# Side jobs of a fused attention and ternary feed-forward kernel issued at three places of a unit, absolute sums finished four units earlier, PSUM copies in two sets on ScalarE

**Profiler page.** The page is one execution under the profiler, slowest core; times in us unless marked ns, Lnnn a source line. Parts: engine busy times, 40 slices in busy tenths (PEclk is TensorE's granted clock), DMA queues, the critical chain, the costliest instruction groups (busy, mean ns, idle before and its releaser), DMA issues.

```text
span 6021.2 us, 91377 instructions; the slowest of 8 cores (5983.0 to 6021.2 us)
## 1 busy us (share of the span) xinstructions
PE 5561.4 (92%) x35772; PEld 3488.0 (58%) x35772; DVE 2612.2 (43%) x3776; ACT 1167.1 (19%) x1452; POOL 292.6 (5%) x484
## 2 busy tenths in 40 slices
PE   5999999999979976639999999999999999999999
PEld 2544444444434655316856866865865875874874
DVE  6032232488979567473422422422432431431441
ACT  5333444322211311101100100100110110110110
POOL 0110000011101111110000000000000000000000
PEclk9999999999989988769999999999999999999999
DMA  8899778698898775775455456456356447347455
GB/s 282 263 302 293 262 264 277 239 312 305 297 305 297 252 253 201 256 242 178 153 185 189 157 183 196 154 180 205 148 172 208 153 173 212 148 177 208 151 183 173
DMA packets 305399, 1322.75 MB, mean 220 GB/s; under 512 B 29200, under 2 KB 78352, under 8 KB 250704
## 3 DMA queue, kind: packets, MB, share of 16 engines
q1 hardware_dynamic: 218128, 845.26, 42.0%
q0 software_dynamic: 68416, 438.07, 21.7%
q10 hardware_dynamic: 18432, 33.56, 1.6%
HBM read 1155.56 MB, written 161.22 MB: 219 GB/s over the span
## 4 chain that ended last, share of the span: by engine, by line
PE 72%; DVE 13%; DMA 8%; issue 3%; SPq 2%; DVEq 0%; ACT 0%; POOL 0%; ACTq 0%; POOLq 0%
PE psB L612 17%; PE psA L612 17%; PE psA L486 7%; PE psA L651 7%; PE psB L651 7%; DVE sto L739 4%; PE psB L486 4%; PE psB L675 3%; PE psA L675 3%; DMA wt<-s_w 3%; PE psA L528 3%; DVE slow L724 2%; DMA sr<-w_b 2%; SPq L365 2%; DVE stats L694 2%
## 5 line engine op out<-in xcount | busy, mean ns | idle before, releaser
L612 PE MATMUL psA<-X,wt 128*128 128x256 f16 x9856 | 1107.6, 275 | 64.1 <-DVE u L902 59.1
L612 PE MATMUL psB<-X,wt 128*128 128x256 f16 x9856 | 1105.0, 274 | 52.2 <-DVE u L902 43.8
L612 PEld LDWEIGHTS psA<-X,wt 128*128 128x128 fp8e4 x9856 | 971.8, 99 | 187.2 <-issue 65.9
L612 PEld LDWEIGHTS psB<-X,wt 128*128 128x128 fp8e4 x9856 | 970.4, 99 | 172.7 <-issue 54.4
L486 PE MATMUL psA<-xnT,wr 128*128 128x512 f16 x4096 | 910.5, 384 | 67.3 <-DMA wr<-s_wqkv 52.1
L486 PEld LDWEIGHTS psA<-xnT,wr 128*128 128x128 bf16 x4096 | 403.6, 99 | 565.9 <-issue 94.8
L651 PE MATMUL psA<-wt,hidA 128*128 128x512 fp8e4 x1408 | 537.8, 382 | 102.7 <-DMA wt<-s_w 61.7
L651 PE MATMUL psB<-wt,hidA 128*128 128x512 fp8e4 x1408 | 537.7, 382 | 0.0
L651 PE MATMUL psA<-wt,hidB 128*128 128x512 fp8e4 x1056 | 406.4, 385 | 71.0 <-DMA wt<-s_w 71.0
L486 PE MATMUL psB<-xnT,wr 128*128 128x512 f16 x2048 | 454.7, 380 | 0.8 <-DVE kvb L861 0.8
L651 PE MATMUL psB<-wt,hidB 128*128 128x512 fp8e4 x1056 | 406.3, 385 | 0.0
(11 more groups left out here) (128 smaller groups left out, 4592.5 us busy)
## 6 DMA issues: line engine op xcount, KB each, us to landing
wt<-s_w SPq DMA_DIRECT2D x352, 896.0 KB, 6.3
sr<-w_b POOLq DMA_DIRECT2D x264, 1024.0 KB, 9.5
wt<-s_w SPq DMA_DIRECT2D x224, 704.0 KB, 5.9
wr<-s_wqkv SPq DMA_DIRECT2D x192, 512.0 KB, 8.8
wtb<-s_wo SPq DMA_DIRECT2D x64, 768.0 KB, 4.7
s_w<-sto POOLq DMA_DIRECT2D x44, 896.0 KB, 7.2
xf<-xin SPq DMA_DIRECT2D x32, 1024.0 KB, 14.4
xr<-xin SPq DMA_DIRECT2D x128, 256.0 KB, 7.8
```

What stands on the lines that cost most here:

```text
L612: ins = q.matmul(bank(4 * h + b)[:, m * 256:(m + 1) * 256], wt[units[m] % WT][:, pa * 1024 + d * 128:pa * 1024 + (d + 1) * 128], X[:, pb * ...
```

**Starting point.**

- profiled execution, its own time: 6023.1 us
- its span on the slowest core (core 3): 6021.2 us
- spans of all cores: 5983.0 to 6021.2 us
- busy: TensorE matmul: 5561.4 us (92%)
- busy: VectorE: 2612.2 us (43%)
- busy: ScalarE: 1167.1 us (19%)
- DMA, mean rate: 220 GB/s

**Computes.**

```python
xn = layernorm(x)                                    # (4, 8192, 2048), no affine part
# attention part
q, k, v = xn @ Wq.T, xn @ Wk.T, xn @ Wv.T            # 2048 x 2048 each
kvt = cumsum(k * v, axis=seq) * sqrt(2048) / 8192
attn = (q * kvt) @ Wo.T
# feed-forward part, h = 5632
quantize = lambda w: clip(round(w / (mean(abs(w)) + 1e-8)), -1, 1)
x1, x2 = xn @ quantize(w1).T, xn @ quantize(w2).T    # w1, w2: (5632, 2048)
ffn = (sigmoid(x1) * x2) @ quantize(w3).T            # w3: (2048, 5632)
out = x + attn + ffn
```

**Change tried.**

- Side jobs: the positions in the projection and first-layer units are three per unit. ScalarE runs them at three places of a unit; VectorE runs the three together: at the same place as before in a projection unit, and behind `c21`, the last operation of a unit, in the first layer (before: between `u2` and `u7`). In the first output half VectorE's two first positions move behind the sums, so that four stand together.
- `A_FIN` goes from 26 to 22: the absolute sums of w1 and w2 are spread over 22 projection units, and the ternary blocks of w1 and w2 with 32 sums of w3 over the remaining 41 (before: 37). `J_FIN` stays.
- ScalarE copies the bank of product 4 (the code calls it `s7`) as well as those of products 1 and 3, and `s1`, `s5`, `s7`, `sg11` and `u2` have two sets each. TensorE's last product of a unit waits for ScalarE's copy `f_s7`. VectorE adds `s7` and `s5`, then `u2`, both from SBUF. ScalarE's `sigmoid_rest` of the unit before moves behind the copy `s5`.

```diff
--- before.py
+++ after.py
@@ -70,9 +70,10 @@
 
 
 
-POS_Z, POS_A, POS_F, POS_O = 4, 20, 84, 106
+
+POS_Z, POS_A, POS_F, POS_O = 4, 20, 20 + 3 * G * EC, 20 + 3 * G * EC + 3 * NP
 POS_END = POS_O + 7
-A_FIN = 26
+A_FIN = 22
 J_FIN = 4
 
 
@@ -83,15 +84,15 @@
     if pos < POS_A:
         return 32 + -(-24 * (pos - POS_Z + 1) // 16)
     if pos < POS_F:
-        a = pos - POS_A
-        if a <= A_FIN:
-            return min(S_ABS12, 56 + -(-(S_ABS12 - 56) * (a + 1) // A_FIN))
-        return S_ABS12 + -(-(S_T12 - S_ABS12) * (a - A_FIN) // (G * EC - 1 - A_FIN))
+        a = pos - POS_A + 1
+        if a <= 3 * A_FIN + 3:
+            return min(S_ABS12, 56 + -(-(S_ABS12 - 56) * a // (3 * A_FIN)))
+        return S_ABS12 + -(-(S_T12 - S_ABS12) * (a - 3 * A_FIN - 3) // (3 * (G * EC - 1 - A_FIN)))
     if pos < POS_O:
-        j = pos - POS_F
-        if j <= J_FIN:
-            return min(S_ABS3, S_T12 + -(-(S_ABS3 - S_T12) * (j + 1) // J_FIN))
-        return S_ABS3 + -(-(S_HALF - S_ABS3) * (j - J_FIN) // (NP - 1 - J_FIN))
+        j = pos - POS_F + 1
+        if j <= 3 * J_FIN + 3:
+            return min(S_ABS3, S_T12 + -(-(S_ABS3 - S_T12) * j // (3 * J_FIN)))
+        return S_ABS3 + -(-(S_HALF - S_ABS3) * (j - 3 * J_FIN - 3) // (3 * (NP - 1 - J_FIN)))
     return S_HALF + -(-(NS - S_HALF) * (pos - POS_O + 1) // 7)
 
 
@@ -196,10 +197,11 @@
     hidA = at("hidA", 4 * HS, F16, 116 * K)
     hidB = at("hidB", 3 * HS, F16, 64 * K)
     sg = at("sg", 768, F16, 97 * K)
-    sg11 = at("sg11", 256, F16, 97 * K + 1536)
+    sg11 = [at(f"sg11{i}", 256, F16, 97 * K + 1536 + i * 512) for i in range(2)]
     vhat = at("vhat", EC * FT, BF16, 100 * K)
     cc = at("cc", 1536, F32, 100 * K)
-    s1, s5, u2, u7 = [at(n, 512, F32, 160 * K + i * 2 * K) for i, n in enumerate(("s1", "s5", "u2", "u7"))]
+    s1, s5, u2, s7 = [[at(f"{n}{k}", 512, F32, (160 * K, 106 * K)[k] + i * 2 * K) for k in range(2)]
+                      for i, n in enumerate(("s1", "s5", "u2", "s7"))]
 
 
     xr = [[[at(f"xr{s}{i}{b}", 512, F32, (0, 169 * K)[s] + (4 * i + b) * 2 * K) for b in range(4)]
@@ -229,7 +231,7 @@
 
     def f2t(r, i):
 
-        return (s1, s5, u2, u7) if i == 0 else ob[r > 0]
+        return (s1[0], s5[0], u2[0], s7[0]) if i == 0 else ob[r > 0]
 
     with ExitStack() as ctx:
         e = ctx.enter_context
@@ -265,7 +267,7 @@
         fin_sum, fin_t = sem("fin_sum"), sem("fin_t")
         kv_mul, kv_scan, kv_car, vh = sem("kv_mul"), sem("kv_scan"), sem("kv_car"), sem("vh")
         x_sum = sem("x_sum")
-        f_u2, f_u7, f_v22, f_c22, f_c12, f_c21 = [sem(n) for n in ("f_u2", "f_u7", "f_v22", "f_c22", "f_c12", "f_c21")]
+        f_u2, f_v22, f_c22, f_c12, f_c21 = [sem(n) for n in ("f_u2", "f_v22", "f_c22", "f_c12", "f_c21")]
         hid11, hid_w, h_sum = sem("hid11"), sem("hid_w"), sem("h_sum")
         o_u2, o_u7, o_v22, o_x = sem("o_u2"), sem("o_u7"), sem("o_v22"), sem("o_x")
         out_sum = sem("out_sum")
@@ -274,7 +276,7 @@
         side_a = sem("side_a")
         gram_evA, mir_evA, tp_ev = sem("gram_evA"), sem("mir_evA"), sem("tp_ev")
         q_cp, k_cp = sem("q_cp"), sem("k_cp")
-        f_s1, f_s5, f_sg11, f_sg = sem("f_s1"), sem("f_s5"), sem("f_sg11"), sem("f_sg")
+        f_s1, f_s5, f_s7, f_sg11, f_sg = sem("f_s1"), sem("f_s5"), sem("f_s7"), sem("f_sg11"), sem("f_sg")
         o_s1, o_s5 = sem("o_s1"), sem("o_s5")
 
         gram_mm, mir_mm, z_mm, tp_mm = sem("gram_mm"), sem("mir_mm"), sem("z_mm"), sem("tp_mm")
@@ -606,7 +608,7 @@
                         elif k == 5:
                             q.wait_ge(f_s5, n + 1)
                         elif k == 6:
-                            q.wait_ge(f_u7, n + 1)
+                            q.wait_ge(f_s7, n + 1)
                         for m in range(2):
                             for d in range(8):
                                 ins = q.matmul(bank(4 * h + b)[:, m * 256:(m + 1) * 256],
@@ -846,7 +848,8 @@
                 ln = v % 2 and (v + 1) // 2 < NT
                 if ln:
                     ln_stats(NT + (v + 1) // 2)
-                side(POS_A + a)
+                for k in range(3):
+                    side(POS_A + 3 * a + k)
                 if ln:
                     ln_scale(NT + (v + 1) // 2)
                 if a == A_FIN:
@@ -890,29 +893,30 @@
                     cv = cc[:].rearrange("p (m b t) -> p m b t", m=2, b=3)
                     q.wait_ge(f_mm, 7 * n + 2)
                     q.wait_ge(f_s1, n + 1)
-                    if n:
-                        q.wait_ge(f_c21, n)
-                    q.tensor_tensor(u2[:], bank(4 * h + 1), s1[:], ALU.add).then_inc(f_u2, 1)
+                    if n >= 2:
+                        q.wait_ge(f_c21, n - 1)
+                    q.tensor_tensor(u2[h][:], bank(4 * h + 1), s1[h][:], ALU.add).then_inc(f_u2, 1)
                     if j:
                         hidden_rest(n - 1)
-                    if g == 0:
-                        side(POS_F + j)
-                    q.wait_ge(f_mm, 7 * n + 4)
+                    q.wait_ge(f_s5, n + 1)
+                    q.wait_ge(f_s7, n + 1)
+                    q.tensor_tensor(s7[h][:], s7[h][:], s5[h][:], ALU.add).then_inc(f_v22, 1)
+                    q.wait_ge(f_v22, n + 1)
                     q.wait_ge(f_u2, n + 1)
-                    q.tensor_tensor(u7[:], bank(4 * h + 3), u2[:], ALU.add).then_inc(f_u7, 1)
-                    q.wait_ge(f_s5, n + 1)
-                    q.wait_ge(f_u7, n + 1)
                     if n == 0:
                         q.wait_ge(st_st[0], 16 * NP)
                         q.wait_ge(st_st[1], 16 * NP)
-                    q.tensor_tensor(cv[:, :, 2, :], two(u7[:]), two(s5[:]), ALU.add).then_inc(f_c22, 1)
+                    q.tensor_tensor(cv[:, :, 2, :], two(s7[h][:]), two(u2[h][:]), ALU.add).then_inc(f_c22, 1)
                     q.wait_ge(f_mm, 7 * n + 5)
                     q.wait_ge(f_sg11, n + 1)
-                    q.tensor_tensor(hs(0, j), bank(4 * h)[:, 256:512], sg11[:], ALU.mult).then_inc(hid11, 1)
+                    q.tensor_tensor(hs(0, j), bank(4 * h)[:, 256:512], sg11[h][:], ALU.mult).then_inc(hid11, 1)
                     q.wait_ge(f_mm, 7 * n + 6)
-                    q.tensor_tensor(cv[:, :, 1, :], two(bank(4 * h + 2)), two(u2[:]), ALU.add).then_inc(f_c12, 1)
+                    q.tensor_tensor(cv[:, :, 1, :], two(bank(4 * h + 2)), two(u2[h][:]), ALU.add).then_inc(f_c12, 1)
                     q.wait_ge(f_mm, 7 * n + 7)
-                    q.tensor_tensor(cv[:, :, 0, :], two(bank(4 * h + 3)), two(u2[:]), ALU.add).then_inc(f_c21, 1)
+                    q.tensor_tensor(cv[:, :, 0, :], two(bank(4 * h + 3)), two(u2[h][:]), ALU.add).then_inc(f_c21, 1)
+                    if g == 0:
+                        for k in range(3):
+                            side(POS_F + 3 * j + k)
                 hidden_rest(g * NP + NP - 1)
                 for p in range(2):
                     r = 2 * g + p
@@ -925,9 +929,6 @@
                         t = f2t(r, i)
                         q.wait_ge(o_s1, 2 * r + i + 1)
                         q.tensor_tensor(t[2][:], bank(4 * i + 1), t[0][:], ALU.add).then_inc(o_u2, 1)
-                    if r == 0:
-                        side(POS_O)
-                        side(POS_O + 1)
                     for i in range(2):
                         t = f2t(r, i)
                         q.wait_ge(o_u2, 2 * r + i + 1)
@@ -949,8 +950,8 @@
                         q.wait_ge(xr_ld[4 * i + 3], 16 * (r + 1))
                         q.tensor_tensor(x[i][3][:], x[i][3][:], t[3][:], ALU.add).then_inc(o_x, 1)
                     if r == 0:
-                        side(POS_O + 2)
-                        side(POS_O + 3)
+                        for k in range(4):
+                            side(POS_O + k)
                     q.wait_ge(o_x, 6 * (r + 1))
                     for what, b, bk in (("wo", 3, 1), (4, 0, 0), (5, 1, 2), (6, 2, 3)):
                         q.wait_ge(o_mm, NO * r + O_END[what])
@@ -1053,11 +1054,12 @@
                 ln = v % 2 and (v + 1) // 2 < NT
                 if ln:
                     ln_root(NT + (v + 1) // 2)
-                side(POS_A + a)
+                side(POS_A + 3 * a)
                 q.wait_ge(w_mm, 3 * a + 1)
                 if a >= 2:
                     q.wait_ge(vh, a - 1)
                 q.activation(qb[a % 2][:], psA[:, 0:1024], AF.Copy, scale=DENOM).then_inc(q_cp, 1)
+                side(POS_A + 3 * a + 1)
                 q.wait_ge(w_mm, 3 * a + 2)
                 if a >= 2:
                     q.wait_ge(kv_mul, a - 1)
@@ -1066,26 +1068,39 @@
                     tp_evict(v)
                 if ln:
                     ln_apply(NT + (v + 1) // 2)
+                side(POS_A + 3 * a + 2)
             for g in range(FG):
                 for j in range(NP):
                     n = g * NP + j
                     h = n % 2
                     q.wait_ge(f_mm, 7 * n + 1)
-                    if n:
```

(33 more changed lines are left out.)

**Effect.** The edit saved 1.5% of the run time.

The changed kernel takes 5949.5 us (median; 5941.7 us the lowest) against 6040.4 us before, measured side by side: a ratio of 0.9853, 95% interval 0.9823 to 0.9883. The profiled execution's slowest core spans 5946.8 us (before 6021.2 us).

A forecast was written before the change was run, and what follows sets the result against it. In group 0's first layer VectorE holds TensorE and would be the bound after the change. 65 + 20 - 5 = 80 us off 6046, and a little more from group 0's early units, gave 5960 us; range 5905 to 6020 us.

The forecast's parts named there:

- The first term: Group 0's first layer: with u7 off VectorE, a unit costs 5 us less over about 13 units with ternary jobs, 65 us.
- the second: Projections: ternary load spread over 41 units instead of 37 gives 20 us back, less 5 us for denser absolute sums.
- the step: Group 0's first layer: u7 off VectorE lets TensorE run products beside the jobs; a unit costs VectorE's busy time.
- The feared price: First projection stretch: denser absolute sums push DMA share from 0.82 towards 0.9 and may return 5 us of the gain.
- The strongest way to the slow side: ScalarE's jobs ahead of copies TensorE needs: late 1 MB loads stall it 4 us more in some 38 units, 6120 us.

**Why the prediction was right, and in which terms it was off.**

The forecast was 5960 us, 1.4% under the median of before, from two gains (65 us in group 0's first layer, 20 us less 5 in the projections) and nothing elsewhere. Measured: 5949.5 us, ratio 0.9853. The first term was well sized (65 us forecast, 70 measured), the second was half of what came (15 us forecast, 33 measured), and two losses stood at nothing (19 us in group 0's first output half, 15 us in groups 1 to 7). That the surplus of the one and these losses cancel is luck.

**The main cause of the gain.** In group 0's first layer VectorE ran its ternary jobs (6.5 us each, quantizing weights) between `u2` and `u7`, and TensorE's last product of the unit waited for `u7`: 103 us in 13 waits. Engines took turns. The change lets TensorE run its products beside the jobs, and the layer fell from 424.3 to 354.3 us. The prediction said that a unit would then cost what VectorE is busy, 6 us plus 6.5 a job, so 19.0 us with two jobs and 12.5 with one; the chain after shows 18.75 and 12.43 us (24.1 and 17.4 before), and VectorE busy 139.6 of 150 us where it was 108.2. It also said that the 103 us couldn't be had in full for that reason, and 70 came. Of the 70, one ternary job (6.5 us) isn't saved but runs later: it starts 2.4 us into the output that follows.

**Which part does it.** The prediction gave the whole effect to taking `u7` off VectorE, onto a ScalarE copy. With the three copies in two sets alone, jobs in their old place, the layer took 370.1 us and a unit with two jobs 19.3 to 19.7 us. With the jobs moved behind `c21` alone (and A_FIN 22), `u7` still on VectorE, the layer took 370.3 us and such a unit 19.1 to 21.2 us. So the copies suffice, as predicted, but the step was too narrow: the place of the jobs does most of it as well. A job behind the unit's last operation overlaps the next unit's first six products, which don't need `u7`; a `u7` that is a ScalarE copy isn't behind the jobs at all. The two layers of 370 us aren't equal work, since moved jobs leave one of 22 ternary jobs to the output. Over the layer and the first output half the copies alone gained 49 us, the moved jobs alone 39 us, both 52 us (55 and 60 us in two runs of both with A_FIN 26). That they don't add fits the shared bound: VectorE's work in a unit is the same with either (with the copies it adds `s7` and `s5` from SBUF in 684 ns where it added the bank in 692 ns), and with both the chain through such a unit, 18.75 us, is VectorE's work alone.

**ScalarE's copies.** The Trainium skill, "Advanced Engine Details and Errata", section on the read-write bubble, says that ScalarE is closer to PSUM and VectorE closer to SBUF. This case's rows agree in direction: ScalarE copies 128x512 fp32 out of PSUM in 585 ns, VectorE's addition with one operand there takes 692 ns. For VectorE itself the move was worth 8 ns an operation; its worth lies in which engine's queue TensorE waits for.

**The projections: right cause, half the size.** The prediction took 20 us back from spreading the ternary jobs of w1 and w2 over 41 units instead of 37, less 5 us for denser sums. With nothing but A_FIN set to 22 the stage fell from 1433.8 to 1399.3 us, ratio of the whole 0.9922 (0.9879 to 0.9965). The way it works was not named: behind A_FIN the list mixes ternary jobs with ScalarE's sums of w3, and all share three `sr` buffers. From 1400 to 1950 us of before, GpSimd's loads waited 324.6 us for ternary jobs to free a buffer and ScalarE 159.3 us for those loads ahead of its sums; with A_FIN 22 alone the second fell to 112.6 us. A sum stands in front of ScalarE's copies `qb`, `xt` and `xnT`, and TensorE waits for those, 22 us a core in the mean before and 2.4 us with A_FIN 22. The two rows of before (total us, times, longest):

```profile
POOL sr L1133 <- DVE sto L739: 324.6, 56, 19.8
ACT sr L998 <- DMA sr<-w_b: 159.3, 13, 31.6
```

The rows fit this way, but no run tests it by itself. The waits make 20 of the 34 us. The mean granted clock of the stage rose from 0.979 to 0.986, by estimate another 10 us (0.7% of 1434 us); what is left isn't attributed. The feared price did not come: the DMA share rose from 0.82 to 0.90 in the stretch from 850 to 1400 us, and TensorE's waits for projection weights stayed at 42 us a core. Three places a unit add nothing once A_FIN is 22: with them and A_FIN 26 the stage took 1423.9 us, with A_FIN 22 it took 1399.3 us without them and 1401.1 us with them.

**The strongest way to the slow side did not happen.** ScalarE's jobs ahead of the copies were to stall TensorE 4 us in some 38 units. With three places and A_FIN 22 the trace shows no wait of TensorE for ScalarE in the projections (600 to 1950 us). In group 0's first layer it waited 26 us for the copy `s7`, in six waits; that copy stands behind a sigmoid that waits for VectorE's `c21`, so this is VectorE's bound and not a late load.

**What was missed: 19 us in group 0's first output half.** The half went from 186.5 to 205.0 us. The prediction had it unchanged: it looked at the length of the ternary work there and left out which job stands ahead of what. The half splits at the matmul that ends TensorE's long wait for w3's weights in it: up to there 68.5 us before and 78.8 after, from there on 117.9 and 126.3 us.

The second part is the order of VectorE's jobs. A ternary job that before ran while VectorE waited for the half's `u7` sums now comes behind them. With that order alone put back the second part took 118.4 us; four kernels with the new order took 124.9 to 126.6 us, three with the old one 117.9 to 119.3 us. So about 7 of the 19 us are this one job's 6.5 us. The half as a whole took 200.0 us then, as the first part was long (81.5 us).

The first part is the layer's last ternary job, moved behind `c21`. SyncE, which loads w3 for the output, waits for the store of that job's result, and its transfers of w3 and of `x` stand behind that wait in order. On core 3 the store starts 3.4 us before the half's first matmul (2435.0) in the kernel before and 8.1 us behind it (2306.3) after, 11.5 us later, and the weights that TensorE needs arrive 9.3 us later, both counted from that matmul (start us, us, what). Before:

```profile
2431.64 6.89 DMA s_w<-sto
...
2440.92 25.00 SPq L365
...
2485.43 19.47 DMA wt<-s_w
```

After:

```profile
2314.42 3.91 DMA s_w<-sto
...
2321.02 33.00 SPq L367
...
2370.39 15.06 DMA wt<-s_w
```

On the way the issue of one transfer of `x` takes 33.0 us instead of 25.0, and the transfer of w3 15.1 us instead of 19.5; why is open. In the three kernels with the last job ahead of the output the first part took 68.5 to 72.2 us, in the five with it behind 74.9 to 81.5 us. No run moved that job alone, so this part is read from the traces and not shown by itself. Over the whole of group 0 (first layer and both halves) the kernel before took 766.4 us, the copies alone 716.4, the moved jobs alone 727.2, the full change 715.3. So moving the jobs behind `c21`, on top of the copies, won 16 us in the layer and gave 13 of them back in the first output half. With A_FIN 26, on the chip that ran the copies alone, both took 706.7 us (cores 4 to 7), so the moved jobs are worth between 1 and 10 us on top of the copies.

**Groups 1 to 7: 15 us more, open.** They have no side jobs, and their first layers take 269.0 us each in both kernels; the time lies in the output halves, where TensorE's waits for w3's transfers are 13 to 19 us longer on three of the four cores compared (37 us instead of 23 on core 0) and the same on the fourth. The copies alone (3232.5 us) and A_FIN 22 alone (3235.7 us) don't have it; the kernels with moved jobs have 9 to 12 us of it (3241.9 us with the copies and A_FIN 26, 3245.5 us without the copies, its code in these groups unchanged). Each figure is one execution, and the cores of one execution differ by up to 29 us here. A different timing of the cores' transfers against each other would fit, but nothing here tested it.

**What to carry to other kernels.**

When a long job of an in-order engine stands between two operations of a pipelined unit, first ask what the waiting engine could do beside it: moving the awaited operation to another engine gave 49 us here, moving the job behind the unit's last operation 39 us. What remains is bounded by the busy engine's total work, so a second cure for the same wait is worth little (both gave 52 to 60 us). Count the next stage too: a job moved past the end of a stage is no gain, and where a load waits for its result (w3's weights here) the move makes that load late. And where jobs of two engines share one ring of buffers, spreading the slower engine's jobs over a few more units (37 to 41) gave 34 us with one constant.

**What the runs showed of the hardware.**

- After an idle gap of 9.9 us TensorE started at its lower clock, 1.2 GHz: 16 matmuls of 256 columns took 3.57 us at a granted clock of 0.50, and the 32 behind them 3.61 us at 1.00. At 2.4 GHz 112 take 12.24 us (1.75 us per 16). Gaps of 3.8 to 4.9 us in the changed kernel had the same effect (3.30 to 3.57 us for the first 16). The Trainium skill, "TensorE: Matmul & The Clock Gate", Part 1, says that the throttled state is the default and activity releases it; the traces agree. A wait that goes away therefore saves more TensorE time than its own length, about 1.8 us more, but no total time while VectorE is the bound.
- One chip granted TensorE 0.94 in a stretch of the projections in which it was busy 248.7 of 250 us, and full speed in the feed-forward stage (269.0 us a layer). The projections with the same code took 32 to 83 us longer there (means of a die), as much as the effect in question or more: such a stage has to be compared on chips whose clock in it is known.
